# Two 16-head attentions: scores of a tile by four groups of 32 array rows into four banks at once

### Which function is being tuned?

```python
# layer 0: query = layernorm(x), key = value = ctx, causal, one chunk of 128 keys
scores = einsum('bhqd,bhkd->bhqk', q, k) * HEAD_DIM ** -0.5
scores = where(k_off > q_idx, -inf, scores)
out    = softmax(scores) @ v
x      = x + tanh(g_xattn[0]) * out
...
# layer 3: the image keys are the 128 context tokens; queries and keys are rms-normalised projections
s   = einsum('bqhd,bkhd->bhqk', q, k_img) * SCALE
out = (softmax(s) @ v_img) @ w_o.T + b_o
x   = x + tanh(g_xattn[3]) * out
```

### Which lines change?

A key's slot is padded for two heads and not four, so a matmul on 32 array rows gives two heads in 256 columns. The scores of a whole tile are eight matmuls, four groups of 32 rows into four banks, once for each half of the bank; the heads of a tile are therefore spread differently over the banks, and the value products follow. They wait until the whole tile before has been subtracted. The order of TensorE is now scores of the tile, values and transposes of the tile before, then the first transposes of the tile; VectorE takes both halves of a tile and then the denominators and the rest of the tile before. In attention 3 ScalarE evicts the transposed output one step earlier. (The end of attention 3 is rearranged in the same way and is left out here.)

```diff
-        kz0 = early[:, 8192:12288].rearrange("p (s j h n) -> p s j h n", s=KR, j=2, h=4)
+        kz0 = early[:, 8192:10240].rearrange("p (s j h n) -> p s j h n", s=KR, j=2, h=2)
...
-                    sp.dma_start(kz[HD * h:HD * (h + 1), t % KR, :, h % 4, :], ctx_cols[HD * h:HD * (h + 1), t, :, :]
+                    sp.dma_start(kz[HD * h:HD * (h + 1), t % KR, :, h % 2, :], ctx_cols[HD * h:HD * (h + 1), t, :, :]
...
                         exp(t, 1, u)
+                        if A == 3 and before:
+                            o_evac(t - 1)
                         evac(t, 1)
...
-                        row_maxima(t, 1, u)
-                        subtract(t, 1, u)
-                        if not first:
-                            add_out(t - 2, u)
-                        if more:
-                            row_maxima(t + 1, 0, 1 - u)
-                        if before:
-                            denominators(t - 1)
-                        if more:
-                            subtract(t + 1, 0, 1 - u)
-                        if before:
-                            norm(t - 1, 1 - u)
-                        if A == 0:
-                            weight_scale(t)
-                            decay_step(t)
...
+                for t in range(NT):
+                    u = t % 2
+                    row_maxima(t, 0, u)
...
+                    subtract(t, 0, u)
...
+                    row_maxima(t, 1, u)
+                    if A == 3 and t >= 2:
+                        add_out(t - 2, u)
+                    subtract(t, 1, u)
+
+                    if t:
+                        denominators(t - 1)
+                        norm(t - 1, 1 - u)
+                    if A == 0:
+                        if t:
+                            add_out(t - 1, 1 - u)
+                        weight_scale(t)
+                        decay_step(t)
+                        if t >= 2 and u == 0:
+                            tile_stats(1, t - 2, sem("resid0"))
+                    elif t >= 3 and u:
+                        tile_stats(7, t - 3, sem("resid6"))
...
-                    wait(pe, sem("att.subbed"), n0 + NC * t + c - 1)
-                    if A == 0:
-                        for b in range(2):
-                            mm(bank(2 * c + b).rearrange("p (h k) -> p h k", h=4), ident_bf[:, :],
-                               causal_bf[:, :].unsqueeze(1).to_broadcast([P, 4, P]), start=True, stop=False)
-                    for b in range(2):
-                        op = mm(bank(2 * c + b), cols(xt_all, t)[64 * b:64 * b + 64, c, :],
-                                kz[64 * b:64 * b + 64, t % KR, c, :, :].rearrange("p h k -> p (h k)"),
-                                start=(A != 0), stop=True, tile_position=(64 * b, 0))
-                    op.then_inc(sem("att.scored"), 1)
+                def mask(t):
+                    for r in range(4):
+                        wait(pe, sem("att.subbed"), n0 + NC * (t - 1) + r // 2 + 1 if t else 0)
+                        mm(bank(r).rearrange("p (h k) -> p h k", h=4), ident_bf[:, :],
+                           causal_bf[:, :].unsqueeze(1).to_broadcast([P, 4, P]), start=True, stop=False)
+
+                def scores(t, r0=0, r1=4):
+                    if r0 == 0:
+                        pe.wait_ge(sem(f"att.k{t % KR}"), 8 * 16 * ((t0n + t) // KR + 1))
+                    wait(pe, sem("att.subbed"), n0 + NC * t)
+                    for c in range(2):
+                        for r in range(r0, r1):
+                            op = mm(ps[:, r, 2 * c * P:2 * (c + 1) * P], cols(xt_all, t)[32 * r:32 * r + 32, c, :],
+                                    kz[32 * r:32 * r + 32, t % KR, c, :, :].rearrange("p h k -> p (h k)"),
+                                    start=(A != 0), stop=(A != 0 or c == 1), tile_position=(32 * r, 0))
+                            if c and r % 2:
+                                op.then_inc(sem("att.scored"), 1)
...
                 for t in range(NT):
...
-                    if t + 1 < NT:
-                        scores(t + 1, 0, 1 - u)
-                    if t:
-                        values(t - 1, 1, 1 - u)
-                    if A == 3 and t >= 2:
-                        project_out(t - 2)
-                    turn(t, 0, u)
-                    if t:
-                        turn_rows(t - 1)
-                    if t + 1 < NT:
-                        scores(t + 1, 1, 1 - u)
-                    values(t, 0, u)
-                    turn(t, 1, u)
-                    if A == 3 and t:
-                        turn_out(t - 1, 1 - u)
+                        if A == 0:
+                            mask(t)
+                        scores(t)
+                    if A == 3 and t >= 2:
+                        turn_out(t - 2, u)
+                    if t:
+                        values(t - 1, 0, 1 - u)
+                        turn(t - 1, 1, 1 - u)
+                    if A == 3 and t >= 2:
+                        project_out(t - 2)
+                    if t:
+                        values(t - 1, 1, 1 - u)
+                    turn(t, 0, u)
+                    if t:
+                        turn_rows(t - 1)
```

More of the change, by code:

```diff
@@ L207, in build @@
         w2u = late[:, :].rearrange("p (j e w n) -> p j e w n", j=2, e=E2 + 1, w=2)
-        kz3 = late[:, 0:4096].rearrange("p (s j h n) -> p s j h n", s=KR, j=2, h=4)
+        kz3 = late[:, 0:2048].rearrange("p (s j h n) -> p s j h n", s=KR, j=2, h=2)
         w_in = late[:, 0:2 * D].rearrange("p (j n) -> p j n", j=2)
@@ L881, in body @@
                             row_out(7, 1)
-                        if A == 3 and before:
-                            o_evac(t - 1)
                 for t0 in range(0, NT, 2):
@@ L1287, in attention @@
                     dve.wait_ge(sem("front.tr"), NT)
-                row_maxima(0, 0, 0)
-                if A == 3:
[L1290 to L1299, removed]
-                        row_maxima(t, 1, u)
-                        subtract(t, 1, u)
-                        if not first:
-                            add_out(t - 2, u)
-                        if more:
-                            row_maxima(t + 1, 0, 1 - u)
-                        if before:
-                            denominators(t - 1)
-                        if more:
-                            subtract(t + 1, 0, 1 - u)
-                        if before:
-                            norm(t - 1, 1 - u)
-                        if A == 0:
-                            weight_scale(t)
-                            decay_step(t)
[L1315 to L1324, removed]
-                if A == 0:
+                for t in range(NT):
+                    u = t % 2
+                    row_maxima(t, 0, u)
+                    if A == 3 and t == 0:
+                        upto(dve, "qkv.sum", NT - 4)
+                    subtract(t, 0, u)
+                    if A == 3 and t == 0:
+                        query_variance()
+                    row_maxima(t, 1, u)
[14 more added lines that the diff above has]
+                        tile_stats(7, t - 3, sem("resid6"))
@@ L1326, in attention @@
+                if A == 3:
+                    dve.wait_ge(sem("att.scored"), 2 * NC * NT)
+                    norm_rows(7, xs3, 0, 12)
+                    add_out(NT - 2, 0)
+                else:
                     x_scale(0, 0)
@@ L1777, in attention @@
                 kz = kz0 if A == 0 else kz3
-                def scores(t, c, u):
-                    if c == 0:
-                        pe.wait_ge(sem(f"att.k{t % KR}"), 8 * 16 * ((t0n + t) // KR + 1))
-                    wait(pe, sem("att.subbed"), n0 + NC * t + c - 1)
-                    if A == 0:
-                        for b in range(2):
-                            mm(bank(2 * c + b).rearrange("p (h k) -> p h k", h=4), ident_bf[:, :],
-                               causal_bf[:, :].unsqueeze(1).to_broadcast([P, 4, P]), start=True, stop=False)
-                    for b in range(2):
-                        op = mm(bank(2 * c + b), cols(xt_all, t)[64 * b:64 * b + 64, c, :],
-                                kz[64 * b:64 * b + 64, t % KR, c, :, :].rearrange("p h k -> p (h k)"),
-                                start=(A != 0), stop=True, tile_position=(64 * b, 0))
-                    op.then_inc(sem("att.scored"), 1)
+                def mask(t):
[5 more added lines that the diff above has]
+                    if r0 == 0:
+                        pe.wait_ge(sem(f"att.k{t % KR}"), 8 * 16 * ((t0n + t) // KR + 1))
+                    wait(pe, sem("att.subbed"), n0 + NC * t)
[6 more added lines that the diff above has]
+                                op.then_inc(sem("att.scored"), 1)
                 def turn(t, c, u):
@@ L1807, in values @@
                         wait(pe, sem("att.cols"), t0n + t)
[L1808 to L1811, removed]
+                    for b in range(2):
+                        for g in range(4):
+                            k = 2 * b + g % 2
```

(29 more changed lines are left out.)

### What does the profiler show before the change?

One profiled execution on the slowest core, in us unless ns is written; L12 is line 12 of the kernel. 1 busy time (PEld: TensorE's weight loads), 2 busy tenths in 40 slices (PEclk: granted clock), 3 DMA queues, 4 the chain that ended last, 5 costly groups with the idle time before them and its releaser, 6 DMA issues.

```text
span 886.0 us, 15903 instructions
## 1 busy us (share of the span) xinstructions
PE 746.5 (84%) x4539; PEld 491.4 (55%) x4539; DVE 587.8 (66%) x1356; ACT 415.0 (47%) x904; POOL 354.7 (40%) x588
## 2 busy tenths in 40 slices
PE   3999795998785379898999969899998699999980
PEld 2455453554342156696788748466667365666650
DVE  5799797677775967874322365688887766444445
ACT  3466565666572013441377645576675133333320
POOL 6000453455446633237467652312122760433440
PEclk9999999999997579958999989899999899999995
DMA  6354309999205892044445354000004221223208
GB/s 211 118 156 156 98 13 279 309 294 312 63 1 217 328 319 70 20 201 150 144 146 153 94 166 141 22 20 21 18 1 156 97 89 48 85 85 89 77 34 284
DMA packets 90651, 117.00 MB, mean 132 GB/s; under 512 B 12437, under 2 KB 81208, under 8 KB 89290
## 3 DMA queue, kind: packets, MB, share of 16 engines
q1 hardware_dynamic: 83802, 99.15, 37.1%
q0 software_dynamic: 6768, 16.86, 5.3%
HBM read 55.04 MB, written 58.43 MB: 128 GB/s over the span
## 4 chain that ended last, share of the span: by engine, by line
PE 49%; DVE 16%; issue 10%; SPq 9%; ACT 7%; POOL 6%; DMA 3%; DVEq 0%; POOLq 0%; ACTq 0%
PE ps L2252 10%; SPq L403 7%; PE ps L2274 5%; PE ps L1799 4%; PE ps L2130 4%; POOL x_rows L607 3%; ACT work L847 2%; PE ps L1789 2%; ACT probs_t L853 2%; PE ps L2005 2%; PE ps L2148 2%; PE ps L2123 2%; PE ps L1834 2%; PE ps L1896 2%; PE ps L1810 1%
## 5 line engine op out<-in xcount | busy, mean ns | idle before, releaser
L853 ACT ACTIVATE probs_t<-ps 128x1024 f32<-128x1024 f32 x64 | 65.5, 1024 | 71.9 <-PE ps L1799 71.9
L1251 DVE TENSOR_REDUCE row_max<-ps 128x8 f32<-128x1024 f32 x64 | 77.5, 1211 | 15.5 <-PE ps L1789 15.4
L1104 ACT ACTIVATE ctx_cols<-ctx_cols 128x256 f32<-128x256 f32 x54 | 22.5, 417 | 119.4 <-DVE ctx_cols L1661 119.4
L1257 DVE TENSOR_TENSOR work<-ps,row_max 128x1024 f32<-128x1024 f32 x64 | 76.9, 1202 | 1.3
L1661 DVE TENSOR_TENSOR ctx_cols<-ps,ctx_rows 128x512 f32<-128x512 f32 x54 | 37.3, 691 | 59.9 <-PE ps L2252 59.7
L1799 PE MATMUL ps<-ident,work 128*128 128x128 f32 x512 | 71.3, 284 | 5.6 <-ACT work L847 4.4
L648 POOL DMA_INDIRECT y_rows<-ctx_cols,w2d x38 | 37.6, 990 | 85.4 <-DMA y_rows<-ctx_cols,w2d 47.1
L2252 PE MATMUL ps<-early,xt 128*128 x152 | 71.5, 593 | 0.0
L1799 PEld LDWEIGHTS ps<-ident,work 128*128 128x128 f32 x512 | 57.8, 144 | 20.9 <-ACT work L847 14.1
L2274 PE MATMUL ps<-early,ctx_cols 128*128 (+1 forms) x216 | 55.9, 382 | 5.6 <-ACT ctx_cols L1109 5.6
L2274 PEld LDWEIGHTS ps<-early,ctx_cols 128*128 128x128 f32 x216 | 40.6, 190 | 34.7 <-issue 24.6
(11 more groups left out here) (326 smaller groups left out, 1873.2 us busy)
## 6 DMA issues: line engine op xcount, KB each, us to landing
x_rows<-pad_row SPq DMA_DIRECT2D x1, 17415.0 KB, 68.0
work<-x_rows SPq DMA_DIRECT2D x77, 129.0 KB, 2.1
x_rows<-pad_row SPq DMA_DIRECT2D x1, 7740.0 KB, 35.8
x_rows<-pad_row SPq DMA_DIRECT2D x1, 7611.0 KB, 93.7
early<-in_w3st SPq DMA_DIRECT2D x8, 512.0 KB, 6.6
work<-y_rows SPq DMA_DIRECT2D x16, 256.0 KB, 2.9
early<-y_rows SPq DMA_DIRECT2D x8, 512.0 KB, 7.4
late<-in_w2u SPq DMA_DIRECT2D x1, 2304.0 KB, 8.6
```

The costliest lines, as they stand in the source:

```text
L853: act.activation(probs_t[:, :, :], ps[:, 4:6, :], ACT.Copy).then_inc(sem("att.evac"), 1)
L1251: dve.tensor_reduce(row_max[:, u, 8 * c:8 * c + 8], scores(c), AX.X, ALU.max).then_inc(sem("att.max"), 1)
L1257: dve.tensor_tensor(probs[:, u, c, :].rearrange("p (h k) -> p h k", k=P), scores(c), row_max[:, u, 8 * c:8 * c + 8].unsqueeze(2).to_broadc ...
```

### How fast was the old version?

| what | us |
|---|---|
| time before, median of 3 runs (lowest to highest) | 890.73 (886.48 to 891.14) |
| the profiled execution: time / span | 886.48 / 886.0 |
| TensorE busy in the span | 746.5 (84%) |
| VectorE busy in the span | 587.8 (66%) |
| ScalarE busy in the span | 415.0 (47%) |
| attention 0, from 57 to 77 us: VectorE busy of 20 us | 19.75 |
| attention 3, from 590 to 610 us: TensorE busy of 20 us | 19.76 |
| attention 3, from 590 to 610 us: VectorE busy of 20 us | 16.48 |
| chain that ended last: TensorE / VectorE / issue / DMA issue by SyncE | 49% / 16% / 10% / 9% |

### What was expected?

VectorE was taken to bound attention 0 and TensorE attention 3. Attention 0 loses 11 us, 5 of them hidden, net 6 us slower; attention 3 does not change within 2 us: 896 us, range 884 to 907.

### Did it help?

The edit cost 1.2% of the run time.

The change made the kernel slower: 900.62 us (899.15 to 901.14, 4 runs) against 889.91 us before (886.48 to 891.14, 4 runs), ratio 1.0125, 95% interval 1.0102 to 1.0149.

What follows compares the result with a forecast made beforehand.

Steps and rivals of the forecast that it cites:

- VectorE bounds attention 0, TensorE attention 3; the change helps TensorE only: Both attentions: VectorE busy 19.75 of 20 us in attention 0, TensorE 19.76 in attention 3; halved score columns help TensorE only.
- One round of scores takes 1.1 to 1.4 us, if the weight loads overlap: Scores in both attentions: two rounds of 1.13 us on two row groups become one of 1.1 to 1.4 on four.
- VectorE idles 0.4 us before its denominators; masks and scores take 2.2 us: Attention 0: VectorE's two 1.2 us passes cannot fill a 2.8 us chain; then two mask pairs and scores take 2.2 us.
- 7.6 us a tile in attention 0, 11 us over 16 tiles: Attention 0: with the half-tile lead given up, a tile takes 7.6 us, 0.7 above before, 11 us over 16 tiles.
- 5 us are hidden because the wait for keys is no longer reached: Attention 0: slower tiles no longer reach the 5.00 us wait for keys, hiding 5 of 11 us; net 6 us slower.
- gross term: Attention 0: the loss of 11 us over 16 tiles, before the 5 us hidden are taken off.
- Attention 3: no change within 2 us: Attention 3: TensorE saves 1 us a tile, but its order puts more in series; 6.9 to 7.1 us a tile.
- The sum, 896 us: Whole kernel: 896 us, range 884 to 907, with chance 0.58 of being slower by over 0.5%.
- The strongest way to the other side, 884 us: Scores take 0.9 us, attention 0 breaks even, attention 3 gains 6 us; chance 0.22 of faster by over 0.5%.

### Why the kernel became slower, and where the prediction stood

The main cause: in attention 0 the new order gives up the half tile by which TensorE ran ahead of VectorE. Before, both engines were busy there almost all the time (20.00 and 19.75 of 20 us, the first row below), so a lighter TensorE could gain next to nothing. Now the two wait for each other in every tile, and behind some of TensorE's gaps its granted clock falls, which lengthens the chain again. The other two rows are attention 0 before and after. Columns: us, busy time of TensorE, of its weight loads, of VectorE, ScalarE and GpSimd with the number of instructions, granted clock, DMA share, GB/s.

```profile
57.00:77.00 20.00, 20.00 (x193) 11.46 (x193) 19.75 (x29) 13.60 (x15) 2.12 (x8) 1.00 0.70 222
22.00:142.00 120.00, 109.48 (x998) 60.62 (x999) 104.45 (x152) 71.30 (x80) 30.68 (x46) 0.97 0.38 117
22.00:154.00 132.00, 99.61 (x1110) 68.20 (x1110) 107.38 (x150) 69.85 (x80) 30.67 (x46) 0.91 0.34 106
```

The output columns are evicted once a tile. From the first to the fifteenth eviction of attention 0 it took 101.45 us before (36.98 to 138.43), 7.25 us a tile with its wait for keys and 6.68 where nothing disturbed it, and 114.67 us after (36.53 to 151.20), 8.19 a tile.

With only attention 3 changed, the kernel took 885.31 us; with attention 0 changed too, 900.62 us, so 15.3 us come from attention 0. With the new order but the key layout and the scores of before, attention 0 ended 11.6 us later than before (by the first activation of the block behind it) at a granted clock of 0.99, so the order is slow without the new layout and without a fall of the clock; the longer scores in its chain are part of these 11.6 us. With the whole change and unread matmuls in TensorE's gaps of attention 0 the granted clock there was 1.00 and not 0.91 and the kernel took 893.94 us: by these medians 6.7 of the 15.3 us are clock, and 8.6 us are the lost lead. By the same mark the traces put the end of attention 0 at 146.3 us before, 160.3 after and 151.4 with the unread matmuls, which makes it 8.9 us for the clock and 5.1 for the lead. Each is about half; the split is not known more sharply.

Point by point:

- *VectorE bounds attention 0, TensorE attention 3; the change helps TensorE only.* Half of it held. The forecast set VectorE's 19.75 of 20 us in attention 0 against TensorE's 19.76 in attention 3 and left out that TensorE was busy for 20.00 of 20 us in attention 0 too: there both engines were full. That less work for TensorE is no gain while VectorE is full held: TensorE became 20 us less busy while the span grew. The Trainium skill, "TensorEngine Tiling (Array Packing)", section PSUM Bottleneck, says that tiling speeds up TensorE but not the evacuation of PSUM, which may become the bottleneck. The traces agree: VectorE's maxima over 1024 elements read from PSUM took 1.21 us before and after, 64 times.
- *One round of scores takes 1.1 to 1.4 us, if the weight loads overlap.* Held: 1.15 us for a whole tile at full clock, against two rounds of 1.13. With the new order and the old, wide scores the kernel took 910.69 us, so in that order the short scores are a gain of 10 us, all of it in attention 3 (7.56 us a tile there with the wide scores, 6.88 with the short ones).
- *VectorE idles 0.4 us before its denominators; masks and scores take 2.2 us.* Held in a tile at full clock: 0.32 us idle, and 2.11 us from the first mask at 62.18 to the end of the scores at 64.29.
- *7.6 us a tile in attention 0, 11 us over 16 tiles.* This is the step that failed, in size. The pace was 8.19 us; with the clock held at 1.00 it was 7.76. Against the 6.9 us from which the forecast started, that is 1.3 us a tile and not 0.7, or 21 us over 16 tiles. The sum took every TensorE duration at full clock and never asked what the clock does once TensorE waits. Behind gaps of 1.11 and 1.41 us the masks took 1.91 and not 1.03 us, the turned rows 1.06 and not 0.60; seven of the sixteen tiles were slowed like this.
- *5 us are hidden because the wait for keys is no longer reached.* Held: in attention 0 no score or mask of the kernel after waits for a key's DMA. With 21 us gross, 5 hidden leave 16, near the 15.3 measured; the forecast had 6, since its gross term was too small.
- *Attention 3: no change within 2 us.* Too cautious: with attention 3 alone changed the ratio to before was 0.9952 (0.9932 to 0.9971), 4.3 us faster, and in the traces of the whole change the stretch of attention 3 is 3.0 us shorter; its tiles take 6.88 us in the mean of a pair, against 7.03.
- *The sum, 896 us.* The time of 900.62 us lies within 5 us of it partly by luck, since two errors were of opposite sign: attention 0 lost 9 us more than forecast, attention 3 gained 3 to 4 us that were not counted.
- *The strongest way to the other side, 884 us.* Its part in attention 3 came near, a gain of 3 to 4 us and not 6. Its part in attention 0 did not: a tile's scores took 1.15 and not 0.9 us, and attention 0 did not break even.

One rival fell and one thing stays open. The new layout (keys padded for two heads, 32-row matmuls) with the old order of the engines runs its tiles at 6.68 and 7.03 us, exactly the undisturbed pace of before, so the narrow matmuls do not explain the slow tiles. That kernel still took 896.7 us (ratio 1.0096); unread matmuls at three waits brought it to 893.45 us (ratio 1.0020, interval 0.9994 to 1.0046), where the kernel before took 887.65 us with the same unread matmuls. Whether a few us of the layout remain beside the clock was not settled.

### What carries over to other kernels?

Giving TensorE less to do gained nothing in the stage in which VectorE was as full, and an order that lets it fill its banks only after that engine has emptied all of them trades away the lead that kept both busy: judge each stage by its own bound, with the busy time of every engine in it, and change only the one that TensorE alone sets (attention 3 alone was 0.5% faster, both together 1.25% slower). When a change opens gaps on TensorE, price the instructions behind the gap at either clock level, and look at the granted clock of that stretch first.

### What did the runs show of the hardware that was not expected?

- Gaps of 1.11 and 1.41 us, with 0.64 us of value products between them, were followed here by a stretch partly at half speed: the clock granted from 67.90 to 74.20 us was 0.73. Gaps of 1.11 and 1.34 us two tiles later were not: the masks behind them took 1.03 us, as at full clock. With less work to do in attention 0 the engine ran at a lower clock there (0.91, against 0.99 with the longer scores in the same order); added matmuls that nobody reads held it at 1.00 over all of attention 0, and the kernel took 6.7 us less.
- Sixteen matmul instructions on four groups of 32 rows, 256 columns each, with their sixteen weight loads, take 1.15 us, as long as four on two groups of 64 rows and 512 columns (1.13 us): four groups do work side by side. The Trainium skill, "TensorE: Matmul & The Clock Gate", section The mechanism of its part on packing, says that a weight load overlaps matmuls in flight only where the row groups differ. The overlap is in this trace, since the loads span 0.74 us inside the 1.15. The restriction is not borne out: eight transposes, each on all 128 rows, have their loads within 0.86 us of the 1.09 us that the transposes take.
